# Two scalings of the down weights on ScalarE instead of VectorE, and small steps reordered in the first six chunks

## The diff under test

Four things change. The scaling `wd_scale` of W_down moves from VectorE to ScalarE, its first half behind the copy of the LO input and its second half behind `w_hi(1)`. The first silu waits for the scales `sug` by a semaphore of their own, no longer for `mx`. In chunk 4 of ScalarE `normalise` moves behind the silu. In chunk 5 of VectorE the steps to `m2d` move from the end of the chunk to a place ahead of `split_hi`.

```diff
+            def wd_scale(b):                       # ScalarE
+                if b == 0:
+                    sc.wait_ge(cols_ready, 1)
+                sc.wait_ge(wd_in[b], 16)
+                sc.activation(wds[:, 1, b], wds[:, 0, b], ACT.Copy,
+                              scale=cols[:, C_WSD.start + b:C_WSD.start + b + 1]).then_inc(wd_scaled, 1)
...
             xT0_copy(LO)
+            wd_scale(0)
             scale_rows(1)
             scale_rows(2)
             wT_copy(1)
-            sc.wait_ge(mx_ready, 1)
+            sc.wait_ge(sug_ready, 1)
             for K in range(NJ * NC):
                 j, c = divmod(K, NC)
-                if c == 3 and 1 <= j < NJ - 1 or K == 4:
+                if c == 3 and 1 <= j < NJ - 1:
                     normalise(PREP, j + 1, (j + 1) % NGRP)
...
                 if K == 0:
                     w_hi(1)
+                    wd_scale(1)
+                if K == 4:
+                    normalise(PREP, 1, 1)
...
-            def wd_scale(b):                       # VectorE
-                dve.wait_ge(wd_in[b], 16)
-                dve.tensor_scalar(wds[:, 1, b], wds[:, 0, b], cols[:, C_WSD.start + b:C_WSD.start + b + 1], None,
-                                  ALU.mult).then_inc(wd_scaled, 1)
...
-            chained(dve.tensor_scalar(sug[:, :], sug[:, :], sumx[:, 0:1], 1.0 / (16.0 * XS * WS), ALU.mult, ALU.mult))
+            dve.tensor_scalar(sug[:, :], sug[:, :], sumx[:, 0:1], 1.0 / (16.0 * XS * WS), ALU.mult, ALU.mult)\
+               .then_inc(sug_ready, 1)
+            dve.wait_ge(sug_ready, 1)
...
-            wd_scale(0)
-            wd_scale(1)
...
-                if K == 5:                         # in prepare(K), at the end of a chunk
-                    dve.wait_ge(mx_T, 1)
-                    chained(dve.tensor_reduce(m2[:, :], T[0][0:2, 0:P], AX_X, ALU.max))
-                    dve.tensor_scalar(m2d[:, :], ident[0:2, 0:2], m2[:, 0:1], None, ALU.mult).then_inc(m2d_ready, 1)
...
+                if K == 5:                         # ahead of the chunk's split_hi and evict_up
+                    dve.wait_ge(mx_T, 1)
+                    chained(dve.tensor_reduce(m2[:, :], T[0][0:2, 0:P], AX_X, ALU.max))
+                    dve.tensor_scalar(m2d[:, :], ident[0:2, 0:2], m2[:, 0:1], None, ALU.mult).then_inc(m2d_ready, 1)
                 if c == 4 and 1 <= j < NJ - 1 or K == 5:
                     split_hi(j + 1)
```

More of the change, by code:

```diff
@@ L205, in macaron_kernel @@
         wlo_ready = sem("wlo_ready")
+        sug_ready = sem("sug_ready")
         mx_ready = sem("mx_ready")
```

## The program it belongs to

```python
x = x + 0.5 * ffn(layernorm(x))          # x is 16 x 256 x 256, fp32
x = x + decay_mix(layernorm(x))          # two decaying sums along a row, weighted, plus bias
x = x + 0.5 * ffn(layernorm(x))          # the same weights

def ffn(x):                              # HIDDEN = 256, INTER = 1024, SCALE = 64
    x = fwht(x * SU_ug) / SCALE
    u = x @ W_up.T * (Wscale_ug[:INTER] * SCALE)
    g = x @ W_gate.T * (Wscale_ug[INTER:] * SCALE)
    x = fwht(silu(g) * u * SU_dp) / SCALE
    return x @ W_down.T * (Wscale_dp * SCALE)
```

## The kernel as it stood

| | |
|---|---|
| median of the runs | 540.97 us |
| the profiled execution | 541.12 us, its span 539.6 us |
| mean granted clock of TensorE | 0.997 |
| TensorE busy | 527.9 us, 98% of the span |
| VectorE busy | 368.1 us, 68% |
| ScalarE busy | 233.2 us, 43% |
| GpSimd busy | 134.4 us, 25% |

### One profiled run, no edit

The page is one execution under the profiler, slowest core; times in us unless marked ns, Lnnn a source line. Parts: engine busy times, 40 slices in busy tenths (PEclk is TensorE's granted clock), DMA queues, the critical chain, the costliest instruction groups (busy, mean ns, idle before and its releaser), DMA issues.

```text
span 539.6 us, 8210 instructions
## 1 busy us (share of the span) xinstructions
PE 527.9 (98%) x3198; PEld 318.0 (59%) x3198; DVE 368.1 (68%) x669; ACT 233.2 (43%) x401; POOL 134.4 (25%) x158
## 2 busy tenths in 40 slices
PE   7898999999999999999999999999999999999997
PEld 6443455665656565656556565656565665656576
DVE  8966654546988979547887953788795378754432
ACT  3784643436254353434435343434534353443320
POOL 1895501004343141104314100432410043100000
PEclk9998999999999999999999999999999999999999
DMA  7802020200202010110202011120302112030102
GB/s 254 331 1 40 1 40 0 40 2 11 29 0 40 2 31 10 21 21 0 41 0 40 1 19 21 41 39 1 79 0 60 21 39 40 1 78 1 40 1 79
DMA packets 38702, 20.46 MB, mean 38 GB/s; under 512 B 32492, under 2 KB 35336, under 8 KB 38664
## 3 DMA queue, kind: packets, MB, share of 16 engines
q1 hardware_dynamic: 38664, 19.94, 14.4%
HBM read 7.88 MB, written 4.19 MB: 22 GB/s over the span
## 4 chain that ended last, share of the span: by engine, by line
PE 90%; DVE 5%; ACT 3%; issue 1%; POOL 0%; DVEq 0%; ACTq 0%; POOLq 0%
PE Dn L528 29%; PE U L514 19%; PE G L514 19%; PE T L514 18%; PE U L444 1%; PE U L546 1%; PE G L546 1%; DVE a L883 1%; DVE rmax L728 1%; DVE wug L740 0%; ACT sil L686 0%; ACT wdn L644 0%; ACT wug L622 0%; ACT xn L631 0%; ACT bfl L610 0%
## 5 line engine op out<-in xcount | busy, mean ns | idle before, releaser
L528 PE MATMUL Dn<-wdn,act 128*128 128x256 f16 x1440 | 176.3, 273 | 0.6 <-DVE wdn L876 0.6
L696 ACT ACTIVATE act<-a 128x512 f16<-128x512 f32 x128 | 80.7, 630 | 198.0 <-DVE a L883 197.9
L528 PEld LDWEIGHTS Dn<-wdn,act 128*128 128x128 f16 x1440 | 140.8, 98 | 42.1 <-DVE wdn L876 1.1
L883 DVE SCALAR_TENSOR_TENSOR a<-U,beta,sil 128x512 f32<-128x512 f32 x89 | 66.2, 744 | 97.2 <-PE U L514 73.0
L514 PE MATMUL G<-xT,wug 128*128 128x512 f16 x534 | 130.8, 381 | 1.4 <-ACT wug L622 0.7
L514 PE MATMUL U<-xT,wug 128*128 128x512 f16 x534 | 130.8, 381 | 0.0
L514 PE MATMUL T<-xT,wug 128*128 128x512 f16 x468 | 107.4, 379 | 0.0
L889 DVE SCALAR_TENSOR_TENSOR act<-act,a 128x512 f16<-128x512 f16 x128 | 101.3, 792 | 0.1
L514 PEld LDWEIGHTS U<-xT,wug 128*128 128x128 f16 x534 | 52.6, 98 | 63.7 <-issue 1.6
L686 ACT ACTIVATE sil<-G,sug 128x512 f32<-128x512 f32 x89 | 60.6, 681 | 54.9 <-PE G L514 53.6
L514 PEld LDWEIGHTS G<-xT,wug 128*128 128x128 f16 x534 | 52.0, 98 | 49.5 <-issue 3.5
(11 more groups left out here) (119 smaller groups left out, 274.9 us busy)
## 6 DMA issues: line engine op xcount, KB each, us to landing
xs<-in_L_attn_x_dram SPq DMA_DIRECT2D x7, 512.0 KB, 11.2
out_dram<-xs SPq DMA_DIRECT2D x14, 256.0 KB, 2.0
wn<-in_L_ffn_W_up_dram SPq DMA_DIRECT2D x4, 256.0 KB, 5.4
wn<-in_L_ffn_W_gate_dram SPq DMA_DIRECT2D x4, 256.0 KB, 5.6
wds<-in_L_ffn_W_down_dram SPq DMA_DIRECT2D x2, 512.0 KB, 7.1
xs<-in_L_attn_x_dram SPq DMA_DIRECT2D x2, 256.0 KB, 3.0
out_dram<-xs SPq DMA_DIRECT2D x4, 128.0 KB, 1.9
xT<-xhl SPq DMA_TRANSPOSE x30, 3.0
```

Source lines behind the costliest of these rows:

```text
L528: mm = pe.matmul(Dn[t // 2][:, (t % 2) * D:(t % 2 + 1) * D], act[:, K % RING, a, t * P:(t + 1) * P], wdn[:, c, w, :], start=(c == 0 and t ...
L696: sc.activation(act[:, K % RING, HI, :], a32[:, K % NB, :], ACT.Copy, scale=1.0 / LO_UP)\
L883: dve.scalar_tensor_tensor(a32[:, K % NB, :], UB[bank_of(K)][:, :], beta[:, c:c + 1], sil[:, K % NB, :], ALU.mult, ALU.mult).then_inc(a32_ ...
```

## Timing with the edit

New time over old: 0.9956, so close to no change.

The changed kernel takes 538.4 us (median of six runs, 538.40 to 540.21), the kernel before, run beside it, 541.07 us. The ratio is 0.9956, with a 95% interval of 0.994 to 0.9972. The kernel is 2.7 us faster; 2.8 us was forecast.

What follows compares the result with a forecast made beforehand. TensorE was taken to bound the kernel, gapless from about 80 us on. The terms -2.4 - 1.7 + 0.5 gave -3.6 us; leaving 0.8 us for waits made it -2.8 us, 538.2 us, range 536.9 to 540.0 us.

Steps and rivals of the forecast that it cites:

- The wait: TensorE's largest wait in the first 70 us, for `m2d` from VectorE's chunk 5, was to go: -2.4 us.
- The clock: Right behind the `m2d` wait, 4.5 us of busy TensorE at clock 0.62 was to run at full speed: -1.7 us.
- ScalarE's pay for the two scalings: ScalarE was to run 0.5 us late into scaling weight group 3, for which TensorE already waits: +0.5 us.
- when `sug` is done: On ScalarE, silu was to start then, 1.2 us earlier; about half counts, because `w_hi(1)` then waits for its folds.
- was not the last there: VectorE's two scalings go, but VectorE was not the last there; no separate gain was put in the sum.
- The allowance: Waits around chunks 7 to 11, as the scales of the down weights come only about 0.5 us sooner: 0.8 us.

## Looking back

### Why the prediction was right, and where its steps were off

The forecast was 538.2 us, 2.8 us less; measured were 538.4 us against 541.07, 2.7 us less. The main cause is what it named: the two small steps to `m2d` stood at the end of VectorE's chunk 5, behind a cast, an eviction and two steps that write LO parts, and TensorE stood idle 2.37 us for them and then ran at a lower clock. With these steps alone moved ahead, the kernel took 538.24 us; with all of the change but this, 541.59 us.

- The wait, forecast at -2.4 us: it went in full. `m2d` was ready at 44.34 us (43.5 us was forecast), before TensorE came to it at 45.11 us.
- The clock, forecast at -1.7 us: right, and shown by itself. With ten useless matmuls in the wait, and `m2d` as late as before, chunk 7 ran at full clock and the time was 539.39 us, 1.7 us less. The Trainium skill, "TensorE: Matmul & The Clock Gate", section "What's actually happening", has the clock gated by how busy the engine has been; the traces agree, with a granted clock of 0.62 behind 2.37 us of idleness and 1.00 with the idle time filled. The fall is likely and not certain: with all of the change but the early `m2d`, one execution waited 2.58 us, kept 1.00 and took 539.91 us, where nine others took 541.5 us or more.
- ScalarE's pay for the two scalings, forecast at +0.5 us: chunk 3 is 0.66 us late. The size is near, but the reason was wrong in two steps. The silu was to start 1.2 us sooner, "when `sug` is done", and started 0.2 us sooner; and VectorE "was not the last there", but TensorE waited 1.25 us for its LO part of group 1, 0.4 us before. The step that failed is that `sug` would keep its length. The sooner scaling let GpSimd start its butterflies at 22.0 us in place of 24.2 us, in the middle of VectorE's short steps. The first of them grew from 0.23 to 1.19 us and the next from 0.17 to 1.18 us, ending at 23.30 and 24.51 us, within 0.05 us of the two butterflies of 1.25 us. With GpSimd held back until these steps were done they took 0.23 and 0.17 us again. In the Trainium skill, "SBUF — State Buffer", section "Who interferes with whom", VectorE and GpSimd share a port pair that one of them takes for a whole instruction, when VectorE is in a two-port mode or reads two inputs in SBUF while GpSimd reads there. This trace agrees, down to steps of 8 and 16 elements; the second step reads two inputs in SBUF, and which mode the first ran in no run shows. Yet holding GpSimd back gave only 0.26 us. With it held the silu did start 1.16 us sooner, and chunk 3 was still 0.40 us late, behind ScalarE's added pass: that is the path of the forecast, and near its 0.5 us.
- Left out of the sum: the later `normalise`. The forecast used it to get `m2d` early, but it also takes away the wait for the silu ahead of chunk 6, 0.2 us in the profile (chunk 6 is 0.27 us late where chunk 3 was 0.66 us late), and lets VectorE start its chunk 4 sooner. Put back, it cost 0.55 us (538.95 us at full clock, against 538.40).
- The allowance, forecast at +0.8 us for waits around chunks 7 to 11 because the scales of the down weights would come only 0.5 us sooner: the waits came, and the term was too small. The scales `feta` came no sooner at all, at 50.08 us against 49.96. Against the kernel before with its idle time filled, so that both ran at full clock, the lead of TensorE was 2.13 us at chunk 7, 1.79 us at chunk 8, 1.77 us at chunk 10, 1.07 us at chunk 11 and 0.98 us at chunk 12: 1.15 us given back.

Why the scales came no sooner can be read from the timelines, of the kernel before and then of the changed one:

```profile
38.27 4.95 POOL L253 TENSOR_TENSOR wds<-wds 128x512 f32<-128x512 f32 x4
...
42.10 0.75 DVE L883 SCALAR_TENSOR_TENSOR a<-U,beta,sil 128x512 f32<-128x512 f32 x1 [1.71 <-ACT sil L686]
42.77 0.99 DVE L889 SCALAR_TENSOR_TENSOR act<-act,a 128x512 f16<-128x512 f16 x1
...
46.99 0.22 DVE L868 TENSOR_SCALAR m2d<-ident,m 2x2 f32<-2x2 f32 x1
...
49.96 1.06 DVE L852 TENSOR_SCALAR feta<-fch,finv 128x8 f32<-128x8 f32 x1
```

```profile
38.92 5.40 POOL L254 TENSOR_TENSOR wds<-wds 128x512 f32<-128x512 f32 x4
...
40.96 0.74 DVE L886 SCALAR_TENSOR_TENSOR a<-U,beta,sil 128x512 f32<-128x512 f32 x1
41.62 1.57 DVE L892 SCALAR_TENSOR_TENSOR act<-act,a 128x512 f16<-128x512 f16 x1
...
43.42 0.92 DVE L933 TENSOR_SCALAR m2d<-ident,m 2x2 f32<-2x2 f32 x1
```

VectorE came to its chunk 4 1.14 us sooner (40.96 against 42.10 us), but beside GpSimd's last butterflies, which ran until 44.32 us, one step took 1.57 us in place of 0.99 us and the `m2d` step 0.92 us in place of 0.22 us, together 1.28 us. VectorE was then busy without a gap until its first step towards `feta`, at 48.51 us (48.39 us before). These butterflies were held back in no run, so this reading is argued from the times and not shown by an experiment.

The timeline of the changed kernel also shows where the largest part of the 1.15 us went. At chunk 10 TensorE waits for the last transposed copy `wdT` of the down weights (L647). ScalarE writes it late, as it waited 2.31 us for an eviction (L886), which VectorE put behind the row statistics (L767). In the changed kernel that chain of ScalarE and VectorE runs from `feta` on without waiting for TensorE, and so it moved ahead less than TensorE did: the last `wdT` starts at 60.48 us, against 61.48 us in the kernel before with its idle time filled, 1.00 us sooner, where TensorE's chunk 10 is 1.77 us sooner.

```profile
50.08 1.06 DVE L859 TENSOR_SCALAR feta<-fch,finv 128x8 f32<-128x8 f32 x1
...
56.76 1.40 DVE L767 BATCH_NORM_STATS2 stats<-xs 128x6 f32<-128x256 f32 x4
...
58.48 0.72 DVE L886 SCALAR_TENSOR_TENSOR a<-U,beta,sil 128x512 f32<-128x512 f32 x1
...
59.24 0.63 ACT L709 ACTIVATE act<-a 128x512 f16<-128x512 f32 x1 [2.31 <-DVE a L886]
...
60.48 0.58 ACT L647 COPY wdT<-T 128x512 f32<-128x512 f32 x1
...
61.12 1.12 PE L478 MATMUL Dn<-wdT,had 128*128 128x512 f32 x2 [0.44 <-ACT wdT L647]
```

The account, in us: the wait -2.37, the clock -1.69, the late chunks net of what the later `normalise` returns +0.27, chunks 7 to 12 +1.15, together -2.64, where the measured difference is -2.67. By parts of the change, at the levels to which most runs of each agree: the early `m2d` -2.84 (541.07 to 538.23), the later `normalise` -0.49 (to 537.74), the scalings on ScalarE with the silu's own semaphore +0.66 (to 538.40). So the scalings on ScalarE, taken together with that semaphore, make the kernel slower, and the kernel without these two is the faster one at full clock. What stays open: the share of the silu's own semaphore in that 0.66 us was not tried apart from the scalings.

### What to carry to other kernels

When a busy engine waits for a tiny step, look first at where that step stands in its own engine's program: here two steps of 0.5 us together, moved ahead of four longer ones, were worth the wait and the lower clock behind it, 4.1 us, of which 1.2 us went to the next waits in the chain. Moving work off an engine has to be priced on both sides and on a third: an input that is ready sooner starts its consumer sooner, and if that consumer is GpSimd, the short steps of VectorE that run then can grow to the length of GpSimd's instructions (here from 0.2 to 1.2 us). Where a change has several parts, run them one by one: the sum was 2.7 us, and one part of it was a loss of 0.66 us.

### What the runs showed of the hardware that was not expected

- A VectorE step of 16 elements a partition took 1.19 us, and one of 8 elements 1.18 us, beside GpSimd's `tensor_tensor` of 512 elements; alone they took 0.23 and 0.17 us. A `tensor_scalar` of 2x2, on two partitions, took 0.92 us beside a butterfly and 0.22 us without one.
- The step that writes `feta`, a `tensor_scalar` of 8 elements, took 1.06 us in both kernels, and in the changed one it ended at 51.14 us, 0.03 us behind GpSimd's memset (49.30 to 51.11 us); another `tensor_scalar` of 8 elements, with GpSimd idle, took 0.17 us. So it seems to be held up also by a GpSimd instruction that only writes; no run took the memset away.
- The clock: with the same idle stretch it fell in some executions and not in others, so one kernel has times 1.7 us apart (539.4 and 541.07 us for the kernel before). A second place where it can fall lies between 12 and 25 us: with the early `m2d` alone, the profiled execution had a clock of 0.87 there and took 538.98 us, 0.75 us more than the others of that kernel; with all of the change but the later `normalise`, an execution with 0.87 there took 540.36 us, 1.4 us more than its lowest level. The stretches of the first:

```profile
12.00:25.00 13.00, 11.74 (x47) 5.54 (x48) 10.45 (x30) 7.53 (x16) 8.42 (x13) 0.87 1.00 367
25.00:32.00 7.00, 6.54 (x30) 3.09 (x28) 4.85 (x7) 6.00 (x12) 7.00 (x6) 1.00 0.12 46
```
